# DLRM tower: another order of TensorE's steps, and three places for the lookup masks

## The diff under test

In STEPS four things move: the last turn of tile 2 goes ahead of the second half of tile 0's layer 1; the first half gram of tile 2 goes ahead of tile 0's layer 2, and tile 0's layer 3 behind tile 1's first half of layer 1; the second half of tile 2's layer 1 is divided into a column ahead of tile 3's last turn and one behind it; the first bottom product of tile 3 goes behind its gram. Apart from that the masks get three places in place of two, with the wait for a free place now on the table three before; the lower part of a table, still in two places, waits for the table two before, behind the masks. The places are packed at a distance of 8 rows, the last one with 10.

```diff
+
+NHOT = 3
+HR = 8
...
         out += early[n:n + 1] + [x]
     out += early[NO - 3:]
     out += [gram[0][0], turn[2][0], gram[0][1], merge[0], gram[1][0], turn[2][1], turn[2][2], gram[1][1]]
-    out += [l1[0][0], turn[2][3], l1[0][1], merge[1], turn[2][4], ("bottom", 1), *l2[0], gram[2][0], l3[0]]
-    out += [l1[1][0], turn[3][0], gram[2][1], l1[1][1], merge[2], turn[3][1], ("bottom", 2), *l2[1], turn[3][2]]
-    out += [l1[2][0], l3[1], turn[3][3], l1[2][1], turn[3][4], ("bottom", 3)]
-    return out + [*gram[3], merge[3], ("rest", T - 1), *l2[2], ("last", T - 1), l3[2], *l2[3], l3[3]]
+    out += [l1[0][0], turn[2][3], turn[2][4], l1[0][1], merge[1], ("bottom", 1), gram[2][0], *l2[0]]
+    out += [l1[1][0], l3[0], turn[3][0], gram[2][1], l1[1][1], merge[2], turn[3][1], ("bottom", 2), *l2[1], turn[3][2]]
+    out += [l1[2][0], l3[1], turn[3][3], ("column", 2, 2), turn[3][4], l1[2][1]]
+    return out + [*gram[3], merge[3], ("bottom", 3), ("rest", T - 1), *l2[2], ("last", T - 1), l3[2], *l2[3], l3[3]]
 
 
 STEPS = steps()
...
-        tbl_sb = sb("tbl_sb", [P, NTBL, OR, D])
-        upper_sb = sb("upper_sb", [P, 2, OR, D], fp32r)
-        lower_sb = sb("lower_sb", [P, 2, OR, D], fp32r)
+        tbl_sb = sb("tbl_sb", [P, (NTBL - 1) * HR + OR, D])
+        upper_sb = sb("upper_sb", [P, HR + OR, D], fp32r)
+        lower_sb = sb("lower_sb", [P, HR + OR, D], fp32r)
-        hot = sb("hot", [P, 2, OR, B], fp32r)
+        hot = sb("hot", [P, (NHOT - 1) * HR + OR, B], fp32r)
...
+        def block_of(i, places, r):
+            return (i - NO) % places * HR + r
+
+        def blocks(i, places, r, n):
+
+            first = block_of(i, places, r)
+            return slice(first, first + n)
+
...
             for i in range(NO):
                 b, a = i % 2, i % NTBL
                 dve.wait_ge(idbc_in[a], 16 * (i // NTBL + 1))
-                if i >= 2:
-                    dve.wait_ge(hot_done, i - 1)
+                if i >= NHOT:
+                    dve.wait_ge(hot_done, i - NHOT + 1)
                 rows = row_f[:, int(ORS[i] == OR)]
                 single = HALF_OF[0] if i == 0 else 0
                 for r in range(single):
-                    nc.vector.tensor_scalar(hot[0:OP, b, r, :], ids_bc[0:OP, a, 0, :], rows[0:OP, r:r + 1],
-                                            None, ALU.is_equal).then_inc(hot_ready, 1)
+                    nc.vector.tensor_scalar(hot[0:OP, block_of(i, NHOT, r), :], ids_bc[0:OP, a, 0, :],
+                                            rows[0:OP, r:r + 1], None, ALU.is_equal).then_inc(hot_ready, 1)
                 dve.wait_ge(less_ready, i + 1)
                 for r in range(single, ORS[i], 2):
-                    nc.vector.tensor_scalar(hot[0:OP, b, r:r + 2, :], ids_bc[0:OP, a, :, :], rows[0:OP, r:r + 1],
-                                            None, ALU.is_equal).then_inc(hot_ready, 2)
+                    nc.vector.tensor_scalar(hot[0:OP, blocks(i, NHOT, r, 2), :], ids_bc[0:OP, a, :, :],
+                                            rows[0:OP, r:r + 1], None, ALU.is_equal).then_inc(hot_ready, 2)
+                if i >= 2:
+                    dve.wait_ge(hot_done, i - 1)
                 dve.wait_ge(upper_ready, 2 * (i + 1))
                 step = HALF_OF[i] if i < 2 else ORS[i]
                 for r in range(0, ORS[i], step):
-                    nc.vector.tensor_tensor(lower_sb[0:OP, b, r:r + step], tbl_sb[0:OP, a, r:r + step],
-                                            upper_sb[0:OP, b, r:r + step].bitcast(fp32),
+                    nc.vector.tensor_tensor(lower_sb[0:OP, blocks(i, 2, r, step)],
+                                            tbl_sb[0:OP, blocks(i, NTBL, r, step)],
+                                            upper_sb[0:OP, blocks(i, 2, r, step)].bitcast(fp32),
                                             ALU.subtract).then_inc(lower_ready, step // HALF_OF[i])
             place_masks(dve)
             for x in STEPS:
...
-                    nc.tensor.matmul(bank, upper_sb[0:OP, b, r, :], hot[0:OP, b, r, :],
-                                     start=(r == 0), stop=False)
+                    nc.tensor.matmul(bank, upper_sb[0:OP, block_of(i, 2, r), :],
+                                     hot[0:OP, block_of(i, NHOT, r), :], start=(r == 0), stop=False)
-                    last = nc.tensor.matmul(bank, lower_sb[0:OP, b, r, :], hot[0:OP, b, r, :],
-                                            start=False, stop=(r == ORS[i] - 1))
+                    last = nc.tensor.matmul(bank, lower_sb[0:OP, block_of(i, 2, r), :],
+                                            hot[0:OP, block_of(i, NHOT, r), :], start=False, stop=(r == ORS[i] - 1))
...
                     pe.wait_ge(h1_ready["act"], 2 * t)
                 bottom(t, 0)
 
+            def layer1_column(t, c):
+                if t > 0 and c == 2:
+                    pe.wait_ge(y_out, t)
+                if c > 0:
+                    bottom(t, c)
+                else:
+                    pe.wait_ge(z_rest_ready, t + 1)
+                    pe.wait_ge(z0_ready, t + 1)
+                for b in (*range(1, NBLK), 0):
+                    last = nc.tensor.matmul(h1_place(t)[c], w1p_sb[:, b, c * P:(c + 1) * P],
+                                            z_sb[:, t % 2, 0, b, :, :].rearrange("p j q -> p (j q)"),
+                                            start=False, stop=(b == 0))
+                return last
+
             def layer1(t, g):
                 if t == 0 and g == 0:
                     first_bottom(t)
-                if t > 0 and g == 1:
-                    pe.wait_ge(y_out, t)
                 for c in (2 * g, 2 * g + 1):
-                    if c > 0:
-                        bottom(t, c)
-                    else:
-                        pe.wait_ge(z_rest_ready, t + 1)
-                        pe.wait_ge(z0_ready, t + 1)
-                    for b in (*range(1, NBLK), 0):
-                        last = nc.tensor.matmul(h1_place(t)[c], w1p_sb[:, b, c * P:(c + 1) * P],
-                                                z_sb[:, t % 2, 0, b, :, :].rearrange("p j q -> p (j q)"),
-                                                start=False, stop=(b == 0))
+                    if ("column", t, c) not in STEPS:
+                        last = layer1_column(t, c)
                 last.then_inc(l1_done, 1)
 
             def other_bottoms(t):
...
                     transposes(x[1], x[2])
                 elif x[0] == "gram":
                     gram(x[1], x[2])
+                elif x[0] == "column":
+                    layer1_column(x[1], x[2])
                 elif x[0] == "l1":
                     layer1(x[1], x[2])
                 elif x[0] == "bottom":
```

More of the change, by code:

```diff
@@ L335, in _, with load_rows @@
         def _(sp):
-            def load_rows(a, r0, r1, table, landed):
-                sp.dma_start(tbl_sb[:, a, r0:r1, :], table[:, r0:r1, :]).then_inc(landed, 16)
+            def load_rows(i, r0, r1, table, landed):
+                sp.dma_start(tbl_sb[:, blocks(i, NTBL, r0, r1 - r0), :], table[:, r0:r1, :]).then_inc(landed, 16)
             def load_table(i):
@@ L345, in load_table @@
                 if i == 0:
-                    load_rows(a, 0, HALF_OF[0], table, first_in)
-                    load_rows(a, HALF_OF[0], ORS[0], table, tbl_in[a])
+                    load_rows(i, 0, HALF_OF[0], table, first_in)
+                    load_rows(i, HALF_OF[0], ORS[0], table, tbl_in[a])
                 else:
-                    load_rows(a, 0, ORS[i], table, tbl_in[a])
+                    load_rows(i, 0, ORS[i], table, tbl_in[a])
             sp.dma_start(ids_sb[:], ids.rearrange("(p t) f -> p t f", p=P)).then_inc(ids_in, 16)
@@ L416, in upper_part @@
                         act.wait_ge(tbl_in[a], 16 * (i // NTBL + 1))
-                    nc.scalar.copy(upper_sb[0:OP, b, r:r + n], tbl_sb[0:OP, a, r:r + n])\
+                    nc.scalar.copy(upper_sb[0:OP, blocks(i, 2, r, n)], tbl_sb[0:OP, blocks(i, NTBL, r, n)])\
                         .then_inc(upper_ready, 1)
```

## The computation

```python
# 512 samples, 26 tables of 1000 to 125000 rows x 128, fp32
e = stack([tbl_f[ids[:, f]] for f in range(26)], axis=1)
all_emb = concatenate([bottom[:, None, :], e], axis=1)        # 512 x 27 x 128
gram = einsum('bfd,bgd->bfg', all_emb, all_emb)
z = gram[:, TRIU_I, TRIU_J]                                   # 351 pairs of a sample
h = concatenate([z, bottom], axis=1)                          # 479
h = maximum(h @ W_top1 + b_top1, 0)                           # 512
h = maximum(h @ W_top2 + b_top2, 0)                           # 256
y = h @ W_top3                                                # 512 x 1
```

## Where the time went without the edit

| | |
|---|---|
| time, median of 3 runs | 104.49 us (104.32 to 104.55) |
| the profiled execution's own time | 104.71 us |
| its span in the profile | 102.8 us |
| busy: TensorE, VectorE, ScalarE, GpSimd | 96.0, 72.5, 61.5, 62.5 us |
| share of TensorE in the chain that ended last | 71% |
| VectorE's 43 two-row masks: one, and all idle time before them | 762 ns, 0.1 us |
| granted TensorE clock | 1.0 (full) throughout |
| TensorE waits for ScalarE's relus ahead of tile 2's first bottom product | 0.4 us |
| TensorE waits for VectorE's merge ahead of the last layer 1 | 0.5 us |

### Profiler output for the unedited kernel

One profiled execution on the slowest core, in us unless ns is written; L12 is line 12 of the kernel. 1 busy time (PEld: TensorE's weight loads), 2 busy tenths in 40 slices (PEclk: granted clock), 3 DMA queues, 4 the chain that ended last, 5 costly groups with the idle time before them and its releaser, 6 DMA issues.

```text
span 102.8 us, 2510 instructions
## 1 busy us (share of the span) xinstructions
PE 96.0 (93%) x977; PEld 80.6 (78%) x977; DVE 72.5 (70%) x160; ACT 61.5 (60%) x147; POOL 62.5 (61%) x69
## 2 busy tenths in 40 slices
PE   5968999899999999999999999989999899998991
PEld 2324765788888888888878999979999898997991
DVE  3069999999999999999980899950618503299120
ACT  4046639498993984993516999942648443197120
POOL 5777777877877777777676767777777730000000
PEclk9999999999999999999999999999999999999999
DMA  1799688986986888999111111112112110000000
GB/s 39 202 391 369 154 287 161 357 303 198 286 282 229 257 292 180 326 387 291 50 51 51 56 53 56 53 54 57 51 51 57 51 51 0 10 0 0 6 0 1
DMA packets 6637, 14.78 MB, mean 144 GB/s; under 512 B 1825, under 2 KB 2337, under 8 KB 6625
## 3 DMA queue, kind: packets, MB, share of 16 engines
q1 hardware_dynamic: 4704, 10.68, 31.9%
q0 software_dynamic: 1920, 3.94, 13.3%
HBM read 14.61 MB, written 0.00 MB: 142 GB/s over the span
## 4 chain that ended last, share of the span: by engine, by line
PE 71%; DVE 14%; DMA 5%; ACT 4%; issue 3%; SPq 1%; DVEq 0%
PE gram_ps L566 14%; PE gram_ps L534 11%; PE gram_ps L529 9%; PE mlp_ps L595 7%; PE turn_ps L547 6%; PE mlp_ps L529 6%; PE mlp_ps L534 6%; DVE hot L489 6%; PE mlp_ps L635 6%; DMA tbl_sb<-in_hot_tables_dram 5%; DVE z_sb L269 4%; DVE lower_sb L494 3%; PE mlp_ps L571 3%; ACT z_sb L269 2%; PE turn_ps L617 1%
## 5 line engine op out<-in xcount | busy, mean ns | idle before, releaser
L390 POOL DMA_INDIRECT emb<-in_tbl_dram,ids_sb x60 | 61.1, 1018 | 20.0 <-issue 15.5
L489 DVE TENSOR_SCALAR hot<-ids_bc,row_f 125x1024 fp32r<-125x1024 int32 x43 | 30.2, 762 | 0.1
L269 DVE COPY z_sb<-gram_ps 32x128 f32<-32x128 f32 (+1 forms) x64 | 17.0, 266 | 11.6 <-PE gram_ps L566 10.8
L269 ACT COPY z_sb<-gram_ps 32x128 f32<-32x128 f32 (+1 forms) x64 | 15.6, 244 | 6.6 <-PE gram_ps L566 5.9
L529 PE MATMUL gram_ps<-hot,upper_sb 125*128 125x512 f32 x64 | 17.2, 407 | 1.1 <-ACT upper_sb L417 0.8
L566 PE MATMUL gram_ps<-embT 128*64 128x56 f32 x512 | 16.3, 223 | 0.5 <-ACT embT L256 0.2
L566 PEld LDWEIGHTS gram_ps<-embT 128*64 128x64 f32 x512 | 15.5, 138 | 1.5 <-issue 0.9
L417 ACT CAST upper_sb<-tbl_sb 125x512 fp32r<-125x512 f32 (+1 forms) x22 | 12.9, 633 | 6.3 <-DMA tbl_sb<-in_hot_tables_dram 6.3
L534 PE MATMUL gram_ps<-hot,lower_sb 125*128 125x512 f32 x64 | 16.3, 396 | 0.4 <-DVE lower_sb L494 0.4
L529 PEld LDWEIGHTS gram_ps<-hot,upper_sb 125*128 125x128 f32 x64 | 11.2, 188 | 4.9 <-ACT upper_sb L417 2.0
L534 PEld LDWEIGHTS gram_ps<-hot,lower_sb 125*128 125x128 f32 x64 | 11.8, 188 | 3.9 <-DVE lower_sb L494 1.4
(11 more groups left out here) (53 smaller groups left out, 74.5 us busy)
## 6 DMA issues: line engine op xcount, KB each, us to landing
tbl_sb<-in_hot_tables_dram SPq DMA_DIRECT2D x9, 512.0 KB, 5.9
ids_bc<-in_ids_t_dram SPq DMA_DIRECT2D x11, 256.0 KB, 5.0
emb<-in_tbl_dram,ids_sb POOLq DMA_INDIRECT x60, 4.2
w1p_sb<-in_w_pairs_dram SPq DMA_DIRECT2D x1, 768.0 KB, 7.7
tbl_sb<-in_hot_tables_dram SPq DMA_DIRECT2D x1, 640.0 KB, 7.2
tbl_sb<-in_hot_tables_dram SPq DMA_DIRECT2D x2, 256.0 KB, 5.1
w_sb<-in_W_top_dram SPq DMA_DIRECT2D x1, 512.0 KB, 10.4
bot_sb<-in_bottom_t_dram SPq DMA_DIRECT2D x1, 256.0 KB, 6.4
```

The lines of the kernel that those rows point to most:

```text
L269: last = copy(dst.rearrange("p w b (k q) -> p w b k q", k=2), own)
L390: pool.indirect_dma_start(emb[:, t % 2, s, :], None, tbls[f], bass.IndirectOffsetOnAxis(ids_sb[:, t, f:f + 1], 0))\
L489: nc.vector.tensor_scalar(hot[0:OP, b, r:r + 2, :], ids_bc[0:OP, a, :, :], rows[0:OP, r:r + 1], None, ALU.is_equal).then_inc(hot_ready, 2)
```

## Timing with the edit

Run time went down by 1.2%.

The changed kernel takes 103.12 us (median of 8 runs, 103.02 to 103.36) against 104.48 us before (8 runs, 104.11 to 104.61): ratio 0.9877, 95% interval 0.9863 to 0.9891. That is 1.36 us by the medians and 1.14 to 1.43 us by the interval.

What follows compares the result with a forecast made beforehand. From 18.33 us on the chain of waits was taken to be almost only TensorE, with holes waiting for ScalarE or VectorE; -0.49 + 0.05 - 0.45 = -0.89 us took 104.49 to 103.6 us, range 103.2 to 104.1 us.

Steps and rivals of the forecast that it cites:

- The masks' third place: VectorE's masks in the lookups: waiting for a free place costs nothing now, so a third place changes the time by 0.
- The first hole: Tile 0's layer 2 starts 0.49 us late behind VectorE's two relus; tile 2's half gram fills that wait: -0.49 us.
- The second hole: Between tile 3's last turn and its gram, mostly ScalarE's copy; a layer 1 column now covers it: -0.45 us.
- The last gather: Gather for tile 3's last turn: lands at 84.7 or 85.6 us, barely in time at worst; pacing may push it 0.2 us.
- The forecast's way to a slower kernel: Paced gathers slip by more than a microsecond and tile 3's earlier last turn waits: 104.9 us; slower by over 0.2%: chance 0.05.
- All behind the gram shifts along: Everything after tile 3's gram comes earlier along with it; no further gain or loss was counted there.
- The 0.05 us given back: ScalarE copies tile 2's last turn ahead of its relus, a copy like the 0.39 us one: +0.05 us.

## Looking back

### Why the prediction was wrong, and where it was right

The direction was right and the size too small: 0.89 us forecast, 1.36 measured by the medians (1.14 to 1.43 by the interval), just outside the range on the fast side. The main cause of the measured outcome is the new order of the steps: TensorE, which has most of the chain of waits from 18 us on, no longer stands at two places (0.49 and 0.45 us), and two of its steps, layers 3 and 1, no longer pay for a dear neighbour (0.31 us). With the new step order alone, without the third place, the kernel took 103.25 against 104.54 us.

**The masks' third place: 0 us forecast, right.** VectorE had idled 0.1 us in all before its masks. With the three places alone the kernel took 104.49 against 104.54 us (ratio 0.9989 to 1.001).

**The first hole: 0.44 us forecast, 0.70 in the trace of the order alone, 0.57 in that of the whole change. This is the step that failed.** The forecast took off the idle 0.49 us ahead of tile 0's layer 2 and gave back 0.05 us for a copy. It took the durations of the steps as fixed while they changed their neighbours. They are not: what follows a gram pays about 0.2 us. The chain of waits of the kernel before already shows it, with two bottom products (L571) and layer 3 (L647) behind a gram and elsewhere:

```profile
61.78 2.01 PE gram_ps L566 x64
63.79 0.42 PE mlp_ps L571 x2
...
67.01 0.22 PE mlp_ps L571 x2
...
70.75 2.01 PE gram_ps L566 x64
72.76 0.54 PE mlp_ps L647 x4
...
84.36 0.34 PE mlp_ps L647 x4
```

Layer 3 took 0.54 us behind a gram and 0.34 behind layer 1; six products of layer 1 took 0.86 us behind a gram, 0.78 behind layer 3 and 0.67 behind layer 2 or a bottom product; layer 2 took 1.98 us behind a gram and 1.79 behind a bottom product that had started late itself. Layer 2 also took 2.02 us behind the 0.49 us wait. So the old order paid two bad starts, layer 2 behind the wait and layer 3 behind the gram, and 0.11 us more for layer 1 behind layer 3. The new order puts the dear start behind the gram on layer 2, which had a dear one anyway: -0.49 for the wait, -0.31 for layers 3 and 1, -0.04 for layer 2, +0.05 for the turn now behind layer 3, and +0.06 for small delays of a turn and a bottom product, all read from the kernel with the order alone, make 0.73 us of rounded pieces, where the starts give 0.70. How the time is shared between a gram and the step behind it rests in part on modelled ends of products; the whole stretch, 9.60 us with the old order and 8.90 with the new, does not.

With layer 3 moved alone, and layer 1 put behind the gram in its place, layer 3 fell by 0.20 us and layer 1 rose to 0.86: the surcharge goes to whoever stands there. That kernel took 104.28 against 104.17 us, no gain (ratio 0.9992 to 1.0019).

The timeline of the kernel before shows how such a start looks: behind the gram the load of weights and its product begin together, behind layer 3 the load runs 0.03 us ahead (PEld is the weight load, PE the product):

```profile
72.68 0.52 PEld L647 LDWEIGHTS mlp_ps<-small_sb,h_sb 128*128 128x128 f32 x4
72.69 0.61 PE L647 MATMUL mlp_ps<-small_sb,h_sb 128*128 128x1 f32 x4
...
73.12 0.53 PEld L595 LDWEIGHTS mlp_ps<-z_sb,w1p_sb 128*128 128x128 f32 x4
73.15 0.58 PE L595 MATMUL mlp_ps<-z_sb,w1p_sb 128*128 128x128 f32 x3
```

After the change, behind layer 1, layer 3's load is 0.11 us ahead:

```profile
73.67 0.53 PEld L666 LDWEIGHTS mlp_ps<-small_sb,h_sb 128*128 128x128 f32 x4
73.78 0.50 PE L666 MATMUL mlp_ps<-small_sb,h_sb 128*128 128x1 f32 x4
```

The Trainium skill, page "TensorE: Matmul & The Clock Gate", section "Step-by-step: what each phase is for", says that TensorE draws a weight load ahead of running products when the row groups don't conflict or the load goes to the background weights. The trace agrees for the 0.11 us behind layer 1. Why the load doesn't come ahead behind the gram's products, whose weights are 64 columns wide, no run here shows.

**The second hole: 0.45 us forecast, 0.45 and 0.46 in the traces.** The copy of tile 3's last turn runs under a column of layer 1, and the bottom product found room behind the gram. By the forecast's own terms (0.44 us and a column of 0.89) that turn would have come at 85.67 us and not near 85.5, as it said; it came at 85.50. The last gather was held back by 0.48 us where I had allowed 0.2, and still landed 0.4 us early. The forecast's way to a slower kernel, gathers that slip by more than a microsecond, did not come about. With this part alone the kernel took 103.97 against 104.54 us.

**"All behind the gram shifts along": nearly right.** It also got 0.07 to 0.08 us shorter, as the first half gram took 2.03 us where it had taken 2.10 behind a wait.

**The 0.05 us given back: for the wrong thing.** The copy of tile 2's earlier last turn delays nothing on TensorE. In the kernel with the order alone, that turn and the batch before it took 0.48 us together in place of 0.44. In the profiled run of the change they took 0.65, but not because the turn was moved: TensorE waited for the gather of the batch before it, whose place is the old one. The wait stands ahead of the first of the four loads of weights:

```profile
65.73 0.42 PEld L561 LDWEIGHTS turn_ps<-ident,emb 128*128 128x128 f32 x4 [0.20 <-DMA emb<-in_tbl_dram,ids_sb]
```

The kernel with layer 3 moved alone, which leaves that last turn at its old place, lost time at the same batch (0.55 us in place of 0.33). So about 0.2 us of the gain is missing from the trace of the change by the chance of a late gather: it shows 1.14 us, 0.05 of it from the start, where the order alone shows 1.24 against the old order. What is left up to the 1.36 us of the medians is in no trace and within the interval.

### What to carry to other kernels

When a reordering changes what stands next to what, read the duration of a step at each kind of neighbour in the trace, and not once: here the first products behind a gram cost about 0.2 us more, those behind a wait 0.07 to 0.27 us more, and one such cost is saved when a step that pays anyway is put at the dear place. Such costs could be read in the trace before the change. A hole in the engine that sets the end is best filled with work that is already released, and the expensive changeover placed where the hole was. An extra buffer brings nothing if the trace shows no idle time before its writer.

### What was not expected of the hardware

- The same six products of layer 1 took 0.67, 0.78 and 0.86 us behind a bottom product, behind layer 3 and behind a gram; sixteen of layer 2 took 1.79, 1.98 and 2.02 us behind a bottom product, a gram and a wait.
- The two bottom products of a layer 1 took 0.22 us behind its other products, 0.42 behind a gram and 0.49 behind a wait for ScalarE.
- The start of an execution varies with the landing of the first table's half, 4.53 to 4.97 us in the seven profiled runs that have it in their chain, and a head start can be lost again: in the run that had it at 4.56 us, the turn of tile 2's fourth batch came 0.4 us earlier than before and took 0.55 in place of 0.33 us, as its gather had not landed.
